# GNN two-layer kernel: node update and relation products moved into the first edge loop, selector built by ScalarE

**Profiler page.** How to read it: one execution, slowest core, us unless ns; L and a number is a source line. 1 busy time by engine, 2 the same in 40 slices (tenths; PEclk the granted TensorE clock), 3 DMA queues, 4 the chain that set the end, 5 groups by cost and what they waited for, 6 DMA issues and landing times.

```text
span 2403.8 us, 45916 instructions
## 1 busy us (share of the span) xinstructions
PE 1559.2 (65%) x10949; PEld 1354.6 (56%) x10950; DVE 1150.8 (48%) x4736; ACT 779.4 (32%) x1748; POOL 1650.0 (69%) x1743
## 2 busy tenths in 40 slices
PE   5288777787878787778796455555555555555542
PEld 4187776677767776667444454445454545444541
DVE  5376565656556565656564333333333333333326
ACT  2032222222222222222364343434343434343436
POOL 3657777777777777777104777777777777777763
PEclk9688889888888888988898665656566656565655
DMA  4612222222222222222584221121122212122211
GB/s 134 137 55 58 65 58 65 58 64 59 65 58 62 61 60 63 58 64 59 176 305 151 52 52 52 52 52 52 52 52 52 52 52 52 52 52 52 52 46 54
DMA packets 126164, 172.70 MB, mean 72 GB/s; under 512 B 42404, under 2 KB 92464, under 8 KB 126144
## 3 DMA queue, kind: packets, MB, share of 16 engines
q0 software_dynamic: 54240, 112.37, 17.9%
q1 hardware_dynamic: 71904, 60.10, 8.2%
HBM read 128.04 MB, written 39.05 MB: 70 GB/s over the span
## 4 chain that ended last, share of the span: by engine, by line
POOL 46%; issue 20%; PE 15%; DMA 7%; DVE 7%; ACT 3%; DVEq 1%; POOLq 1%; SPq 0%; ACTq 0%
POOL rows L498 46%; PE bank L632 4%; PE bank L704 4%; DMA rows<-src_rows,idx_stage 4%; PE bank L602 2%; PE bank L614 2%; PE bank L636 2%; DMA rows<-rel_rows,idx_stage 2%; DVE pre L971 1%; DMA win_mem<-win_mem 1%; DVE pre L981 1%; ACT msg L780 1%; ACT msg L776 1%; PE bank L685 1%; DVE onehot L959 1%
## 5 line engine op out<-in xcount | busy, mean ns | idle before, releaser
L498 POOL DMA_INDIRECT rows<-src_rows,idx_stage x832 | 800.0, 961 | 267.1 <-issue 238.5
L632 PE MATMUL bank<-onehot,msg 128*128 128x128 f32 x3328 | 644.9, 354 | 508.9 <-ACT msg L780 413.6
L498 POOL DMA_INDIRECT rows<-rel_rows,idx_stage x832 | 787.9, 947 | 262.4 <-issue 262.1
L632 PEld LDWEIGHTS bank<-onehot,msg 128*128 128x128 f32 x3328 | 556.1, 253 | 540.8 <-ACT msg L780 437.2
L998 DVE TENSOR_TENSOR agg<-agg,bank 128x128 f32 x416 | 118.9, 286 | 777.8 <-PE bank L632 644.4
L602 PE MATMUL bank<-ident,onehot 128*128 128x128 f32 x1664 | 353.2, 359 | 211.7 <-DVE types L960 155.9
L780 ACT ACTIVATE msg<-rows,edge_w 128x128 f32<-128x128 f32 x832 | 265.5, 390 | 453.0 <-DMA rows<-rel_rows,idx_stage 400.0
L602 PEld LDWEIGHTS bank<-ident,onehot 128*128 128x128 f32 x1664 | 262.3, 187 | 239.7 <-issue 187.0
L959 DVE TENSOR_SCALAR onehot<-node_iota,rel 128x128 f32<-128x128 f32 x1664 | 379.4, 301 | 30.4 <-issue 30.4
L768 ACT CAST onehot_t<-bank 128x512 bf16<-128x512 f32 x416 | 242.7, 583 | 453.9 <-PE bank L602 423.0
L971 DVE SCALAR_TENSOR_TENSOR pre<-w_dist,dist,rows 128x128 f32<-128x128 f32 x832 | 236.6, 346 | 252.8 <-DMA rows<-src_rows,idx_stage 252.7
(11 more groups left out here) (158 smaller groups left out, 853.3 us busy)
## 6 DMA issues: line engine op xcount, KB each, us to landing
rel_rows<-hs SPq DMA_DIRECT2D x49, 512.0 KB, 2.7
rows<-src_rows,idx_stage POOLq DMA_INDIRECT x832, 2.5
rows<-rel_rows,idx_stage POOLq DMA_INDIRECT x832, 2.5
upd_rows<-hs SPq DMA_DIRECT2D x26, 256.0 KB
rows<-in_x_dram SPq DMA_DIRECT2D x24, 256.0 KB, 2.9
rows<-upd_rows SPq DMA_DIRECT2D x12, 512.0 KB, 4.4
hs<-in_x_dram SPq DMA_DIRECT2D x26, 128.0 KB
src_rows<-rows POOLq DMA_DIRECT2D x12, 256.0 KB, 2.8
```

The source lines that it names most:

```text
L498: nc.gpsimd.indirect_dma_start(rows[:, s, j, :], None, table, bass.IndirectOffsetOnAxis(ap=idx_stage[:, s // HALF, c:c + 1], axis=0),).the ...
L632: ins = nc.tensor.matmul(bank[4 + b][:, 0:P], msg[:, b, j, :], onehot[:, s % 4, j, :], start=(j == 0), stop=(j == QT - 1))
```

**Starting point.**

- median of 3 runs: 2408.93 us (2408.89 to 2409.69)
- profiled execution, its own time: 2405.66 us
- its span: 2403.8 us
- PE busy: 1559.2 us (65%)
- DVE busy: 1150.8 us (48%)
- ACT busy: 779.4 us (32%)
- POOL busy: 1650.0 us (69%)
- DMA bytes: 172.70 MB, mean 72 GB/s
- chain that ended last: POOL 46%, issue 20%, PE 15%, DMA 7%, DVE 7%, ACT 3%

**Computes.**

```python
# layer 0
m = relu(concat(x[src], x[dst], edge_weight) @ W_msg + b_msg)
aggr = segment_sum(m, dst)
u = x @ W_res + relu(concat(x, aggr) @ W_upd + b_upd)
x = layernorm(x + u)
# layer 1
h = einsum('ni,rio->rno', x, W)                    # relation products
counts = max(segment_sum(1, edge_type * N + dst), 1)
agg = segment_sum(h[edge_type, src] / counts[edge_type, dst], dst)
out = agg + x @ root + bias
out = batchnorm(out) * gamma + beta
x = layernorm(x + out * tanh(softplus(out)))
```

**Patch.** 46 of the 49 blocks are updated, normalised and multiplied inside the first edge loop, one pair of blocks in each iteration, three iterations behind the edges (LAG); the last three are done after the loop. Iterations before the first complete pair do the same work on pair 0. A count of edges that come too late for their block is added to the test that chooses between one pass and many. Each pair's x1 rows and root columns go to HBM and are read back, the root columns before the second loop and x1 before the last stage. The lookup selector is no longer a transposed one-hot: SyncE loads each quad's 512 target numbers, broadcast to 128 partitions, four quads ahead, and ScalarE takes Square(target - window start - partition) and then Relu(1 - that), which is 1 where they are equal and 0 elsewhere. In both loops TensorE's transposes of the one-hot are gone. Each slot has two gather semaphores in place of one, each for two of its four gathers. The copies of target numbers to HBM are made during the preparation.

```diff
-    PASSES = 1 + BLOCKS
-    PAIRS = BLOCKS // 2
-    assert PAIRS <= ITERS and BLOCKS % 2 == 1
+    PASSES = 2 + BLOCKS
+    LAG = 3
+    KEPT = 2 * (ITERS - LAG)
+    REST = BLOCKS - KEPT
+    assert REST == 3
     BODY_T = SLOTS * QT
     STAGE_T = HALF * QT
     SC = max(d for d in range(1, 513) if N % d == 0)
     NST = N // SC
     PREP_STEPS = 4
-    UPD_STEPS = 8
+    UPD_STEPS = 7
+    AHEAD = 4
...
+            def load_targets(n, i, s):
+
+                sp.wait_ge(d_sq.sem, d_sq.after(n + s))
+                sp.dma_start(dst_all[:, s % AHEAD, :], dst_rows[bass.ds((i * SLOTS + (s + AHEAD)) * (QT * P), QT * P)].partition_broadcast(P)
+                             ).then_inc(d_l[(s + AHEAD) % SLOTS], 16)
+
+            def write_relations(j, q, n):
+                for h in range(2):
+                    sp.wait_ge(b_hc[h].sem, b_hc[h].after(n * 2 + j))
+                sp.dma_start(rel_blocks[:, bass.ds(q + j, 1), :], hs[:, j:j + 1, :]).then_inc(b_w[j], 16)
+
             with sp.Fori(0, passes) as p:
                 with sp.Fori(0, ITERS) as i:
                     it = sp.snap(p * ITERS + i)
-                    q = sp.value_load(pair_tab[0:1, bass.ds(i, 1)], min_val=0, max_val=PAIRS * 2 - 2)
-                    sp.wait_ge(p_tr.sem, p_tr.after(it - 1))
-                    sp.dma_start(pair_x, x_blocks[:, bass.ds(q, 2), :]).then_inc(p_l, 16)
-                    sp.wait_ge(p_c.sem, p_c.after(it))
-                    sp.dma_start(upd_blocks[:, bass.ds(q, 2), :, :], upd_out).then_inc(p_w, 16)
...
+                    n0 = sp.snap(it * SLOTS)
+                    related = pair_of(sp, i)
+                    updated = pair_of(sp, i + 1)
+                    coming = pair_of(sp, i + 2)
+                    for s in range(SLOTS):
+                        load_targets(n0, i, s)
+                        if s == 3:
+                            sp.wait_ge(a_y.sem, a_y.after(it))
+                            sp.dma_start(xp[:, :, :], x_blocks[:, bass.ds(coming, 2), :]).then_inc(a_l, 16)
+                        if s == 4:
+                            sp.wait_ge(b_rootc.sem, b_rootc.after(it))
+                            sp.dma_start(root_cols[:, bass.ds(related * P, 2 * P)], rootb[:, :, :].rearrange("p k c -> p (k c)")).then_inc(b_rw, 16)
+                        if s == 5:
+                            write_relations(0, related, it)
+                        if s == 6:
+                            sp.wait_ge(a_x1.sem, a_x1.after(it))
+                            sp.dma_start(x1_blocks[:, bass.ds(updated, 2), :], x1p[:, :, :]).then_inc(a_st, 16)
+                        if s == 7:
+                            write_relations(1, related, it)
...
+            sp.wait_ge(b_rootc.sem, b_rootc.after(end))
+            sp.dma_start(root_cols[:, (KEPT - 2) * P:KEPT * P], rootb[:, :, :].rearrange("p k c -> p (k c)")).then_inc(b_rw, 16)
+            for j in range(2):
+                write_relations(j, KEPT - 2, end)
+            for k in range(REST):
+                for h in range(2):
+                    sp.wait_ge(b_hc[h].sem, b_hc[h].after(end * 2 + (2 + k)))
+                sp.dma_start(rel_blocks[:, KEPT + k:KEPT + k + 1, :], hs_r[:, k:k + 1, :]).then_inc(b_w[0], 16)
+            sp.dma_start(x1_blocks[:, KEPT:BLOCKS, :], x1_r[:, :, :]).then_inc(a_st, 16)
+            sp.wait_ge(b_rw, (end + 1) * 16)
+            sp.sem_inc(gm, 1)
+            sp.wait_ge(a_sum.sem, a_sum.after(end - 1))
+            sp.sem_inc(gm, 1)
+            sp.dma_start(agg[:, 0:KEPT * P], root_cols[:, 0:KEPT * P]).then_inc(s_rootl, 16)
...
+            with sp.Fori(0, passes) as p:
+                with sp.Fori(0, ITERS) as i:
+                    n0 = sp.snap((end + p * ITERS + i) * SLOTS)
+                    for s in range(SLOTS):
+                        load_targets(n0, i, s)
+            sp.wait_ge(a_st, (end + 1) * 16)
+            sp.sem_inc(gm, 1)
+            sp.dma_start(x1[:, :, :], x1_blocks).then_inc(s_x1l, 16)
...
-                                ).then_inc(l["gathered"][s], 16)
+                                ).then_inc(l["gathered"][s][j // 2], 16)
 
             pool.wait_ge(s_tab, 1)
             pool.wait_ge(aw[0], 16 * (GROUPS // 2 + 1))
             pool.wait_ge(aw[1], 16 * (GROUPS // 2))
-            pool.wait_ge(s_tupc, 1)
             gather(0, src_rows)
 
 
...
-            for k in range(GB):
-                pool.wait_ge(u_hw[k], 16 * (GROUPS + (k == 0)))
             gather(1, rel_rows)
...
-                        def turn(s):
-                            b, n = s % 2, n0 + s
-                            pe.wait_ge(l["onehot_ready"].sem, l["onehot_ready"].after(n))
-                            pe.wait_ge(l["turned_copied"].sem, l["turned_copied"].after(n - 2))
-                            for j in range(QT):
-                                ins = nc.tensor.transpose(bank[b][:, j * P:(j + 1) * P], onehot[:, s % 4, j, :], ident[:, :])
-                            ins.then_inc(l["onehot_turned"].sem, 1)
...
-                            pe.wait_ge(l["turned_copied"].sem, l["turned_copied"].after(n))
+                            pe.wait_ge(l["selector_ready"].sem, l["selector_ready"].after(n))
...
+                            pe.wait_ge(a_l, (it + 1) * 16)
+                            pe.wait_ge(b_rootc.sem, b_rootc.after(it - 1))
                             for j in range(2):
-                                ins = nc.tensor.transpose(bank[6][:, j * P:(j + 1) * P], pair_x[:, j, :], ident[:, :])
-                            ins.then_inc(p_tr.sem, 1)
-
-                        def multiply_pair():
-                            pe.wait_ge(p_tc.sem, p_tc.after(it))
-                            pe.wait_ge(p_c.sem, p_c.after(it - 1))
+                                ins = nc.tensor.transpose(bank[6][:, j * P:(j + 1) * P], xp[:, j, :], ident[:, :])
+                            ins.then_inc(a_xt.sem, 1)
+                            turn_x1(it)
+
+                        def update_pair():
+
+                            pe.wait_ge(a_xc.sem, a_xc.after(it))
+                            pe.wait_ge(a_y.sem, a_y.after(it - 1))
                             for j in range(2):
-                                for u, w in enumerate((w_up[:, 0, :], w_self[:, :])):
-                                    ins = nc.tensor.matmul(bank[7][:, (j * 2 + u) * P:(j * 2 + u + 1) * P], pair_xT[:, j, :], w,
-                                                           start=True, stop=True)
-                            ins.then_inc(p_mm.sem, 1)
-
-                        turn(0)
+                                part = bank[7][:, j * P:(j + 1) * P]
+                                nc.tensor.matmul(part, xpT[:, j, :], w_up[:, 0, :], start=True, stop=False)
+                                nc.tensor.matmul(part, aT[:, j, :], w_up[:, 1, :], start=False, stop=True)
+                                ins = nc.tensor.matmul(bank[7][:, (2 + j) * P:(3 + j) * P], xpT[:, j, :], w_self[:, :], start=True, stop=True)
+                            ins.then_inc(a_mm.sem, 1)
+
                         for s in range(SLOTS):
-                            if s + 1 < SLOTS:
-                                turn(s + 1)
                             look_up(s)
                             if s >= 1:
                                 scatter(s - 1)
+                            if k == 0 and s == 0:
+                                turn_pair()
                             if k == 0 and s == 1:
-                                turn_pair()
-                            if k == 0 and s == HALF:
-                                multiply_pair()
+                                update_pair()
+                            if k == 0 and s == 2:
+                                root_pair(it)
+                            if k == 0 and 3 <= s < 7:
+                                relation(it, (s - 3) // 2, (s - 3) % 2)
                         scatter(SLOTS - 1)
+
+            def turn_x1(n):
+
+                pe.wait_ge(a_x1.sem, a_x1.after(n - 1))
+                pe.wait_ge(b_tc.sem, b_tc.after(n - 1))
+                for j in range(2):
+                    ins = nc.tensor.transpose(bank[6][:, (2 + j) * P:(3 + j) * P], x1p[:, j, :], ident[:, :])
+                ins.then_inc(b_t.sem, 1)
+
+            def root_pair(n):
+
+                pe.wait_ge(b_tc.sem, b_tc.after(n))
+                nc.tensor.matmul(bank[6][:, 0:2 * P], w_ro[:, :], x1T[:, :, :], start=True, stop=True).then_inc(b_root.sem, 1)
+
+            def relation(n, j, h):
+                pe.wait_ge(b_hc[h].sem, b_hc[h].after(n * 2 + j - 1))
+                nc.tensor.matmul(bank[h][:, :], x1T[:, j, :], w_r[:, h * (R // 2):(h + 1) * (R // 2), :],
+                                 start=True, stop=True).then_inc(b_h[h].sem, 1)
...
+            end = pe.snap(pe.value_load(passes_i[0:1, 0:1], min_val=1, max_val=PASSES) * ITERS)
+            turn_x1(end)
+            pe.wait_ge(a_l, (end + 1) * 16)
```

(195 more changed lines are left out.)

278 lines of the change are left out of this document (111 added, 167 removed).

**Effect.** New time over old: 0.9569, so faster.

| | before | after |
|---|---|---|
| median | 2408.91 us (4 runs, 2407.54 to 2409.69) | 2304.55 us (4 runs, 2304.11 to 2306.84) |
| profiled execution, its own time | 2405.66 us | 2306.84 us |
| its span | 2403.8 us | 2305.1 us |

The ratio is 0.9569, with a 95% interval of 0.9553 to 0.9586: 104 us less by the medians. The profiled execution of before lies 3.3 us under its median and that of after 2.3 us over its own, so the two traces differ by 98.7 us, and some 6 us of the difference of the medians are not in them.

The account below looks back on a forecast made before the run. The prediction took GpSimd's gather issue to bound both edge loops, with the hole between them as the saving. 2409 - 105 (saved from the hole) + 12 (additions) = 2316 us, range 2298 to 2345.

Parts of the forecast that it names:

- GpSimd paces both loops at 5.0 us for four gathers: Both edge loops: GpSimd's 1,664 indirect gathers take some 2,100 of the 2,404 us, whatever the other engines do.
- what lies between the loops: Between the edge loops: a 146 us hole in GpSimd's issue, holding drain, norm and relation products; 105 us saved.
- The size of what stays serial: Between the loops, for the last three blocks: 22.6 us to first x1, 9.4 products, 9.2 wait; 41 us.
- the gathers' pace survives the added traffic: Both loops: target numbers add 256 KB per quad, about 52 GB/s; gathers expected to keep 0.94 + 0.30 us.
- The adverse case: Both loops: target loads compete with gathers, 0.1 us more each, 166 us, about 2480 us; slower given 0.05.
- the other engines have room: In the loops: VectorE's some 4 us per iteration fits 9.5 us idle; ScalarE stays under half busy.
- the charge of 12 us for the rest: Longer start, root columns' reload before loop two, and a few waits for staged indices: 12 us added.

**Why the prediction was right, and where a step missed.**

- **Main cause: GpSimd's gathers set the time, and 109 us of the hole between the two edge loops went.** It was forecast that GpSimd paces both loops at 5.0 us for four gathers, and that only what lies between the loops can be saved. The hole, the time in which GpSimd issues no gather, fell from 145.6 to 36.8 us, the two loops stayed at 1068 and 1040 us (1066 and 1041 before), and the median fell by 104.4 us. With the update moved alone, and the one-hot transposed by TensorE as before, the kernel took 2308.5 us; with the selector built by ScalarE alone it took 2402.4 us, where the kernel before took 2407.9 beside both. So the move is worth about 99 us and the selector about 5. With the second loop's first gather held until the root columns were back, the hole was 11.1 us longer, the span 11.3 us and the median 9.2 us: each microsecond of this hole costs the kernel about one.
- **The size of what stays serial held, a little on the high side.** It was put at 41 us: 22.6 us from the last gather to the first normalised group, 9.4 us for a group's products, and 9.2 us for the wait behind the last ones. It measured 36.8 us, and 34.2 us in another execution. In the trace the last gather of the first loop ends at 1152.1 us, x1 of the last three blocks is ready at 1175.1, their relation products end at 1183.2, and the first gather begins at 1188.9: the three parts are 23.0, 8.1 and 5.7 us. The 9.4 us were for four blocks, not three. The 9.2 us of the kernel before already held products: its last block's relation products ran from 1286.4 to 1288.3 us, inside the wait that ended at 1293.5.
- **That the gathers' pace survives the added traffic held, but the reason given was read too simply.** It was that they kept 0.94 + 0.30 us beside a DMA share of 0.50 between 60 and 150 us. That share is an average. While the gathers were issued, from 85 to 121 us, it was 0.92, and the issue kept its pace even so; but a gather's rows took 9.4 us to land there (median; 2.5 us later in the loop), VectorE waited 23.0 us for TensorE's look-ups, and GpSimd then stopped for 13.1 us until VectorE had staged new indices. So the rows showed the pace of issue under heavy traffic, and not that such traffic is free. In the changed kernel the share in the first loop was 0.51, a gather took 965 ns, not 962, and its rows landed in 2.6 us. Without the loads of target numbers in the loops the kernel took 2303.2 us. The adverse case, 0.1 us more for each gather and 2480 us, did not come.
- **That the other engines have room held.** In the first loop TensorE went from 810 to 847 us of some 1067, VectorE from 628 to 697 and ScalarE from 258 to 548. VectorE's part is 2.6 us for each iteration, where some 4 were forecast. ScalarE's 548 us are 51%, a little over the "under half" of the forecast: a Square of 0.72 and a Relu of 0.63 us replace a cast of 0.58 us, and each iteration has two activation table loads of 1.28 us, one ahead of the square root and one ahead of the iteration's first Square, which were not counted. They lie off the path that sets the time.
- **The step that missed is the charge of 12 us for the rest, which came close only by luck.** It named the longer start, the reload of the root columns and more waits for staged indices. The start cost 2 us, and the traces show nothing for the other two: the second loop didn't get longer, and GpSimd's waits for staged indices were 19 us in all, after 22 before. What the forecast did not name was the other reload, of the normalised rows (3.2 MB), issued while the last gathers were under way. The last gathered rows were used 6 us later than before, and the tail behind the last gather grew from 69.2 to 76.3 us. With that reload held until the sums were done, the tail was 70.6 us beside 75.5 in the changed kernel run next to it, and the median 2.8 us lower. With the selector alone, so with the target loads and the lower clock but without this reload, the tail was 69.5 us. So 105 - 12 = 93 us were forecast, and the traces show 98.7: a hole that shrank by 109 us and not 105, and 10 us of additions for 12, most of them in another place than those named. The median fell by 104.4 us, 11 more than forecast.
- **What stays open.** The two medians differ by 6 us more than the two traces. Executions of one kernel scatter by nearly as much: two traces of the changed kernel have spans of 2305.1 and 2300.1 us, with 2.6 us of that in the hole and 1.8 in the first loop. The selector's own 5 us (2.9 to 7.5 by the interval) are seen only in part: its trace alone is 2.5 us shorter. Each slot's second gather semaphore came with the moved update in every run, so its part of the 99 us is not known.

**What to carry to other kernels.**

Find the engine whose instructions come at a fixed pace, and measure the time in which it issues nothing: in this kernel that hole could be read from one timeline, and the gain followed it to within 5 us, while a lighter TensorE alone brought 5 us. A DMA share averaged over a long stretch can hide a burst and the stop behind it, so read it over the very time of the work that it is held against. When work moves under such a loop, add up the slack of each engine there, in waits and not in busy shares, and then look at bulk transfers at the loop's ends: here a reload issued while the last small gathers were in flight held them back by 5 to 6 us.

**What the runs showed of the hardware.**

- TensorE's clock followed its work. With the transposes taken out of the kernel before, the granted clock fell from 0.83 to 0.67 in the first loop and from 0.62 to 0.50 in the second, where 0.50 is the lower level, 1.2 GHz, throughout; with the transposes kept beside the moved update it was 0.83 and 0.63. So 832 matmuls less in the first loop left TensorE's busy time at 822 us, after 810: the rest ran slower. The Trainium skill, in "TensorE: Matmul & The Clock Gate", section "Part 1: The HAM clock gate", says that the throttled clock is the default and that activity releases it; these traces agree in that less work left the clock lower.
- A 3.2 MB load from one queue delayed the last gathered rows of another by 5 to 6 us (8.8 against 3.1 us from the end of the last gather's issue to the first use), while 256 KB loads for each quad, at twice the DMA share, changed nothing in the kernel's time that can be measured: a gather's rows landed in 2.6 us beside them in the first loop and in 2.5 without. The Trainium skill, in "DMA: Bandwidth & Descriptors", section "SWDGE vs HWDGE vs iDMA", says that GpSimd's DMAs and those of SyncE feed different queues in the same DMA engines, and that each engine takes turns between its queues; the delay agrees with shared engines, and no run here shows the turns themselves.
